# A selective scan cut from halves to quarters, and the batch edges of a long cross-attention rearranged

### Which function is being tuned?

```python
def _selective_scan(u, A_log, D_skip, W_dt, b_dt, W_B, W_C):      # layer 0
    A = -jnp.exp(A_log)                       # 128 x 16 states
    dt = jax.nn.softplus(u @ W_dt + b_dt)
    Bt = u @ W_B
    Ct = u @ W_C
    def step(h, inp):
        dt_t, B_t, C_t, u_t = inp
        dA = jnp.exp(dt_t[..., None] * A)
        h = dA * h + (dt_t * u_t)[..., None] * B_t[:, None, :]
        y = jnp.einsum('bdn,bn->bd', h, C_t)
        return (h, y)
...
# layer 1, cross-attention over the context
    k = jnp.einsum('bsd,de->bse', key, Wk)
    kh = jnp.einsum('bsd,dh->bsh', k, wk_h) + bk_h
...
# layer 3, cross-attention: 16 heads of 64, 2048 context rows and one null key a batch
    k = jnp.concatenate([nk, k], axis=2)
    v = jnp.concatenate([nv, v], axis=2)
    q = l2norm(q) * q_scale
    k = l2norm(k) * k_scale
    sim = jnp.einsum('bhid,bhjd->bhij', q, k) * SCALE
    attn = jax.nn.softmax(sim.astype(jnp.float32), axis=-1).astype(sim.dtype)
    out = jnp.einsum('bhij,bhjd->bhid', attn, v)
    out = out.transpose(0, 2, 1, 3).reshape(b, -1, INNER)
    out = out @ Wout
```

### Which lines change?

The scan goes in four quarters of four states; B and C are first made once, as rows (four matmuls into four groups of 32 partitions, kept as `BC`), and each state is spread from 32 partitions of `BC`, four states from the four groups. The products by C overwrite the states, so their additions may come after the next quarter's spreads. One batch of masked attention's keys is made in each quarter. In layer 3 the null scores of all batches come first; the sums over the keys are four matmuls of 512 columns into four groups of partitions, a ScalarE copy and four transposes; the gathered context is copied out bank by bank, two by ScalarE and two by VectorE; VectorE's finishing steps of a batch each come one tile later. The diff, cut (left out: the moved places in the arena, renamed semaphores, GpSimd's four cuts of the decay, the packed weights):

```diff
-        DBU = ARENA[:, 9472:9472 + 4096]
-        HS = ARENA[:, 13568:13568 + 4096]
+        DBU = ARENA[:, 9472:9472 + 2048]
+        HS = ARENA[:, 11520:11520 + 4096]
+        BC = ARENA[:, 4736:4736 + 512]
...
+            def context_keys_act(b):
+                nc.scalar.wait_ge(sem("context_keys"), AC.due("context_keys"))
+                act(KT[:, b, :], bank(3), ACT.Identity, bias=w("l1x_bkh"))\
+                    .then_inc(sem("context_keys_kept"), AC.sends("context_keys_kept"))
+
+            for q in range(4):
+                due = AC.due("l0a_scan", lag=2)
+                if due is not None:
+                    nc.scalar.wait_ge(sem("l0a_scan"), due)
+                for n in range(4):
+                    at = (q % 2 * 4 + n) * 512
+                    last = act(DA[:, at:at + 512], DT, ACT.Exp, scale=ANEG[:, q * 4 + n:q * 4 + n + 1])
                 last.then_inc(sem("l0a_decay"), AC.sends("l0a_decay"))
-
-            
-            nc.scalar.wait_ge(sem("x_ready"), AC.due("x_ready", n=2))
-            for b in range(B):
-                nc.scalar.wait_ge(sem("context_keys"), AC.due("context_keys"))
-                act(KT[:, b, :], bank(1 + b % 2), ACT.Identity, bias=w("l1x_bkh"))\
-                    .then_inc(sem("context_keys_kept"), AC.sends("context_keys_kept"))
+                if q:
+                    context_keys_act(q - 1)
+            context_keys_act(B - 1)
...
+            def keep_sums():
+
+                nc.scalar.wait_ge(sem("l3x_l"), AC.due("l3x_l", n=2, lag=1))
+                act(HT[:, :], bank(SUM_BANK), ACT.Copy).then_inc(sem("l3x_l_rows"), AC.sends("l3x_l_rows"))
+
+            def keep_z(c):
+
+                act(ZS[:, c * 512:(c + 1) * 512], bank(4 + c), ACT.Copy).then_inc(sem("l3x_z_kept"), AC.sends("l3x_z_kept"))
...
+                for c in range(2):
+                    nc.scalar.wait_ge(sem("l3x_z"), AC.due("l3x_z"))
+                    keep_z(c)
+                AC.due("l3x_z")
                 if b + 1 < B:
...
+            nc.vector.wait_ge(sem("l0a_product"), DV.due("l0a_product"))
+            ve.tensor_copy(BC, bank(4)).then_inc(sem("l0a_u"), DV.sends("l0a_u"))
...
-            for half in range(2):
-                for n in range(8):
+            for q in range(4):
+                half = slice(q % 2 * 2048, (q % 2 + 1) * 2048)
+                for n in range(4):
+                    at = n * 512
                     nc.vector.wait_ge(sem("l0a_bc"), DV.due("l0a_bc"))
-                    if half:
-                        nc.vector.wait_ge(sem("l0a_added"), DV.due("l0a_added"))
-                    ve.tensor_tensor(DBU[:, n * 512:(n + 1) * 512], bank(SPREAD_BANKS[(n + half * 16) % 6]), DTU, ALU.mult)\
+                    ve.tensor_tensor(DBU[:, at:at + 512], bank(SPREAD_BANKS[(q * 8 + n) % 6]), DTU, ALU.mult)\
                         .then_inc(sem("l0a_bc_taken"), DV.sends("l0a_bc_taken"))
                 nc.vector.wait_ge(sem("l0a_bc_taken"), DV.sent("l0a_bc_taken"))
                 nc.vector.wait_ge(sem("l0a_decay_cut"), DV.due("l0a_decay_cut"))
-                ve.tensor_tensor_scan(HS, DA, DBU, 0.0, ALU.mult, ALU.add).then_inc(sem("l0a_scan"), DV.sends("l0a_scan"))
+                if q >= 2:
+                    nc.vector.wait_ge(sem("l0a_added"), 4 * (q - 1))
+                ve.tensor_tensor_scan(HS[:, half], DA[:, half], DBU, 0.0, ALU.mult, ALU.add)\
+                    .then_inc(sem("l0a_scan"), DV.sends("l0a_scan"))
                 nc.vector.wait_ge(sem("l0a_scan"), DV.sent("l0a_scan"))
-                for n in range(8):
+                for n in range(4):
+                    at = (q % 2 * 4 + n) * 512
                     nc.vector.wait_ge(sem("l0a_bc"), DV.due("l0a_bc"))
-                    ve.tensor_tensor(DBU[:, n * 512:(n + 1) * 512], HS[:, n * 512:(n + 1) * 512],
-                                     bank(SPREAD_BANKS[(n + 8 + half * 16) % 6]), ALU.mult)\
+                    ve.tensor_tensor(HS[:, at:at + 512], HS[:, at:at + 512], bank(SPREAD_BANKS[(q * 8 + 4 + n) % 6]), ALU.mult)\
                         .then_inc(sem("l0a_bc_taken"), DV.sends("l0a_bc_taken"))
-            nc.vector.wait_ge(sem("l0a_added"), DV.due("l0a_added", n=8))
+            nc.vector.wait_ge(sem("l0a_added"), DV.due("l0a_added", n=16))
...
+            def keep_z(b):
+                nc.vector.wait_ge(sem("l3x_z"), DV.due("l3x_z", n=3))
+                ve.tensor_copy(ZS[:, 1024:1536], bank(6)).then_inc(sem("l3x_dve_kept"), DV.sends("l3x_dve_kept"))
...
+                nc.vector.wait_ge(sem("l3x_l"), DV.due("l3x_l", n=2))
+                sums = bank(SUM_BANK if b < B - 1 else 1).rearrange("p (i c w) -> p c i w", i=4, w=32)[:, :, :, 0]
+                ve.tensor_tensor(ln.rearrange("p (c i) -> p c i", c=4), sums,
+                                 PN[:, b * H:(b + 1) * H].rearrange("p (c i) -> p c i", c=4), ALU.add)\
...
+                null_scores(b)
+            for b in range(B):
                 for k in range(DEEP):
                     scale(b, k, k)
-                    if b and k == 1:
+                    if b and k == 0:
+                        keep_z(b - 1)
+                    if b and k == 2:
                         finish_sums(b - 1)
-                    if b and k == 2:
+                    if b and k == 3:
                         finish_values()
-                    if k == 3:
-                        null_scores(b)
                 with DV.loop(TILE_GROUPS - 1, made=[("l3x_scores_taken", 16)],
                              seen=[("l3x_scores", 16), ("l3x_gathered", 4), ("l3x_summed", 4)]) as i:
                     for k in range(DEEP):
                         scale(b, k, DEEP * i + (DEEP + k))
                 if b:
                     finish_out(b - 1)
+            keep_z(B - 1)
...
+            for j in range(4):
+                last = mm(PSUM[32 * j:32 * j + 32, 4, :], w("l0a_WBC"), U, start=True, stop=True)
+            last.then_inc(sem("l0a_product"), PE.sends("l0a_product"))
+
             def spread(k):
 
-                name, n = ("l0a_WB", "l0a_WC")[k // 8 % 2], k // 16 * 8 + k % 8
+                n = k // 4 % 2 * N + k // 8 * 4 + k % 4
                 due = PE.due("l0a_bc_taken", lag=6)
                 if due is not None:
                     nc.tensor.wait_ge(sem("l0a_bc_taken"), due)
-                mm(bank(SPREAD_BANKS[k % 6]), w(name)[:, n:n + 1].broadcast_to([P, P]), U, start=True, stop=True)\
-                    .then_inc(sem("l0a_bc"), PE.sends("l0a_bc"))
-
-            def add_state(half, n):
-
-                nc.tensor.wait_ge(sem("l0a_bc_taken"), 16 * half + 8 + n + 1)
-                mm(bank(1), ident, DBU[:, n * 512:(n + 1) * 512], start=half == 0 and n == 0,
-                    stop=half == 1 and n == 7, skip_group_check=True)\
+                r = 32 * (k % 4)
+                mm(bank(SPREAD_BANKS[k % 6]), ident[r:r + 32, r + n:r + n + 1].broadcast_to([32, P]), BC[r:r + 32, :],
+                   start=True, stop=True).then_inc(sem("l0a_bc"), PE.sends("l0a_bc"))
+
+            def add_state(q, n):
+
+                nc.tensor.wait_ge(sem("l0a_bc_taken"), 8 * q + 4 + n + 1)
+                at = (q % 2 * 4 + n) * 512
+                mm(bank(1), ident, HS[:, at:at + 512], start=q == 0 and n == 0, stop=q == 3 and n == 3, skip_group_check=True)\
                     .then_inc(sem("l0a_added"), PE.sends("l0a_added"))
 
-
-            for half in range(2):
-                for k in range(22 * half, 16 * half + 14):
-                    spread(k)
-                for n in range(8):
-                    add_state(half, n)
-                    if 16 * half + 14 + n < 32:
-                        spread(16 * half + 14 + n)
+            def context_keys_pe(b):
+                due = PE.due("context_keys_kept", lag=1)
+                if due is not None:
+                    nc.tensor.wait_ge(sem("context_keys_kept"), due)
+                for c in range(4):
+                    at = b * S + c * 512
+                    last = mm(PSUM[32 * c:32 * c + 32, 3, :], FOLDED, CT[:, at:at + 512], start=True, stop=True)
+                last.then_inc(sem("context_keys"), PE.sends("context_keys"))
+
+            nc.tensor.wait_ge(sem("l0a_u"), PE.due("l0a_u"))
+            nc.tensor.wait_ge(sem("l1x_product_kept"), PE.due("l1x_product_kept"))
+            for k in range(8):
+                spread(k)
+            context_keys_pe(0)
+            for q in range(4):
+                if q < 3:
+                    for n in range(4):
+                        spread(8 * (q + 1) + n)
+                for n in range(4):
+                    add_state(q, n)
+                if q < 3:
+                    for n in range(4):
+                        spread(8 * (q + 1) + 4 + n)
+                    context_keys_pe(q + 1)
...
+            def finish_sums(b, at):
+                nc.tensor.wait_ge(sem("l3x_summed"), PE.due("l3x_summed", n=KEY_TILES))
+                due = PE.due("l3x_out_kept", lag=1)
+                if due is not None:
```

(92 more changed lines are left out.)

### What does the profiler show before the change?

How to read it: one execution, slowest core, us unless ns; L and a number is a source line. 1 busy time by engine, 2 the same in 40 slices (tenths; PEclk the granted TensorE clock), 3 DMA queues, 4 the chain that set the end, 5 groups by cost and what they waited for, 6 DMA issues and landing times.

```text
span 1304.6 us, 12999 instructions
## 1 busy us (share of the span) xinstructions
PE 1125.1 (86%) x4766; PEld 639.2 (49%) x4766; DVE 615.9 (47%) x1049; ACT 425.2 (33%) x586; POOL 312.4 (24%) x93
## 2 busy tenths in 40 slices
PE   6996779966999967774969999999999999998558
PEld 4664335734666624543846444544454445445434
DVE  3886763244688842224442433443444444332345
ACT  3664404314555540331225332223223232232011
POOL 0000000000000000000001666646645663665000
PEclk9998799967799975885889999999989998998569
DMA  8100000030000020041000000000000000000100
GB/s 353 72 1 1 0 1 1 1 129 1 1 1 1 1 97 0 1 168 74 1 1 1 21 20 17 17 16 17 20 13 17 20 20 12 17 20 1 70 1 9
DMA packets 21366, 40.15 MB, mean 31 GB/s; under 512 B 2496, under 2 KB 18880, under 8 KB 19648
## 3 DMA queue, kind: packets, MB, share of 16 engines
q1 hardware_dynamic: 21312, 39.41, 8.1%
HBM read 39.14 MB, written 0.26 MB: 30 GB/s over the span
## 4 chain that ended last, share of the span: by engine, by line
PE 52%; DVE 6%; ACT 5%; issue 1%; POOL 1%; POOLq 0%; DVEq 0%
PE PSUM L1928 16%; PE PSUM L1932 16%; PE PSUM L1478 1%; PE PSUM L2038 1%; PE PSUM L1957 1%; PE PSUM L1963 1%; PE PSUM L1513 1%; PE PSUM L1842 1%; ACT ARENA L682 1%; PE PSUM L1898 1%; ACT ARENA L597 1%; PE PSUM L1428 1%; POOL RSTD L366 1%; PE PSUM L1976 1%; PE PSUM L2052 1%
## 5 line engine op out<-in xcount | busy, mean ns | idle before, releaser
L422 POOL TENSOR_TENSOR ARENA<-ARENA 128x2048 f32<-128x2048 f32 x64 | 288.7, 4511 | 196.3 <-ACT ARENA L682 196.3
L1287 DVE TENSOR_TENSOR ARENA<-PSUM,RK 128x512 f32<-128x512 f32 x256 | 175.4, 690 | 272.6 <-PE PSUM L1928 271.0
L1928 PE MATMUL PSUM<-ARENA,CK 128*128 128x512 f32 x512 | 258.4, 608 | 5.1 <-DVE ARENA L1287 4.3
L1932 PE MATMUL PSUM<-ARENA,CK 128*128 128x512 f32 x512 | 254.0, 599 | 5.8 <-ACT ARENA L704 3.7
L682 ACT ACTIVATE ARENA<-ARENA,CK 128x2048 f32<-128x2048 f32 x64 | 128.2, 2002 | 350.0 <-DVE ARENA L1287 350.0
L1932 PEld LDWEIGHTS PSUM<-ARENA,CK 128*128 128x128 f32 x512 | 97.4, 191 | 132.3 <-issue 112.3
L1928 PEld LDWEIGHTS PSUM<-ARENA,CK 128*128 128x128 f32 x512 | 97.9, 195 | 127.7 <-issue 98.4
L366 POOL TENSOR_TENSOR RSTD<-VE,MHALF 128x4 f32<-128x4 f32 x15 | 15.1, 1009 | 542.4 <-DVE VE L750 542.4
L1446 PE MATMUL PSUM<-WK,CT 128*128 128x512 f32 x256 | 124.1, 607 | 0.0
L452 ACT ACTIVATE SQ<-PSUM 128x512 f32<-128x512 f32 x128 | 76.2, 597 | 67.3 <-PE PSUM L1446 59.5
L771 DVE TENSOR_REDUCE RK<-SQ 128x8 f32<-128x512 f32 x128 | 84.8, 682 | 14.1 <-ACT SQ L452 12.0
(11 more groups left out here) (386 smaller groups left out, 1403.5 us busy)
## 6 DMA issues: line engine op xcount, KB each, us to landing
CT<-in_ctxT SPq DMA_DIRECT2D x4, 1024.0 KB, 9.7
CK<-in_l0f_experts SPq DMA_DIRECT2D x1, 4096.0 KB, 22.6
CK<-in_ctxk SPq DMA_DIRECT2D x1, 4096.0 KB, 12.2
ARENA<-in_l2f_experts SPq DMA_DIRECT2D x2, 2048.0 KB, 8.5
CK<-in_ctxT SPq DMA_DIRECT2D x64, 64.0 KB, 1.8
CK<-in_ctxr SPq DMA_DIRECT2D x64, 64.0 KB, 1.9
ARENA<-in_l2f_experts SPq DMA_DIRECT2D x1, 3072.0 KB, 14.3
WB<-in_wb SPq DMA_DIRECT2D x1, 2802.5 KB, 11.1
```

The costliest lines, as they stand in the source:

```text
L422: nc.gpsimd.tensor_tensor(LS[b % 2], LS[b % 2], PR[:, k % 2, :], ALU.add)\
L1287: ve.tensor_tensor(PR[:, k % 2, c * 512:(c + 1) * 512].rearrange("p (j n) -> p j n", j=4), PSUM[:, c % 2, :].rearrange("p (j n) -> p j n", ...
L1928: mm(bank(c % 2), CTT[:, k, :], qpb[:, b, c * 512:(c + 1) * 512], start=True, stop=True)\
L1932: return mm(bank(4 + c), CKT[:, k, :], PR[:, k % 2, c * 512:(c + 1) * 512], start=first, stop=final, skip_group_check=True)
```

### What were the times without the change?

| what | us |
|---|---|
| median of 3 runs | 1304.03 (1300.39 to 1306.56) |
| profiled execution, its time / its span | 1306.4 / 1304.6 |
| TensorE busy, whole span | 1125.1 (86%) |
| VectorE / ScalarE / GpSimd busy | 615.9 / 425.2 / 312.4 |
| score matmuls of layer 3 (L1928), 512 records | 258.4 busy, 5.1 idle before them |
| gather matmuls of layer 3 (L1932), 512 records | 254.0 busy, 5.8 idle before them |
| layer 0's scan: first product by B starts / bank of sums read | 139.88 / 193.03 |
| layer 3's first score matmul / last gather copied out | 704.53 / 1198.86 |

### What did the forecast say?

VectorE was taken to bound the scan and TensorE layer 3. Savings of 8 us in the scan, 1.5 from the keys and about 13.5 in layer 3 made 23 us, giving 1281 us, range 1271 to 1292.

### Did it help?

Change in run time: -2.5%.

The changed kernel takes 1270.01 us (median of 4 runs, 1268.34 to 1270.91) beside 1302.39 us for the kernel before in the same comparison: ratio 0.9746, 95% interval 0.9717 to 0.9775, or 32.4 us less (29.3 to 36.9 by the interval). The profiled execution took 1269.5 us, its span is 1267.7 us.

A forecast was written before the change was run, and what follows sets the result against it.

The forecast's parts named there:

- The time for an edge: Layer 3's batch edges: waits, sums, clock, last batch and null scores, less a VectorE loss, save about 13.5 us.
- The clock behind the one-column sums: Layer 3 edges: TensorE's clock drops for some 3 us in two of three batches; avoiding it saves 3.5 us.
- Wide sums and transposes: Layer 3 edges: about 1.8 us replaces 3.63 of one-column matmuls, and 1.24 of wait goes; terms 3.7 and 5.5 us.
- Behind the last batch: End of layer 3: 1.97 us of wait and 6.29 of sums at half clock become about 5, saving 3.3.
- VectorE's later finishing steps: Layer 3: VectorE's last step, one tile later, stands before the turn; about 1 us lost in each of three batches.
- Null scores ahead of the batches: Layer 3: the null scores were hidden already; making them first gains 0.5 us.
- The scan: Scan, first product to reading of the sums: VectorE needs 9.7 us a quarter; 53.2 us becomes 45, 8 saved.
- The last additions: End of the scan: about 4 us of additions stand behind VectorE's four quarters of 39 us, making 43.
- the 2 us added for further waits: Scan stage: 45 us was taken where quarters and last additions came to 43 us.
- the four spreads must overlap: Scan: TensorE's 11.6 us a quarter with spreads one by one falls well under VectorE's 9.7 if four overlap.
- The keys: Layer 1's masked-attention keys, 5.28 us behind the block: moving them into the scan saves 1.5 us.
- The other side: Scan: TensorE, with gaps in every quarter, stays at half clock; stage about 89 us, kernel 1325; slower had chance 0.03.

### Why was the prediction wrong?

The main cause of the measured 32.4 us is the new form and place of the sums over the keys at layer 3's batch edges. With nothing but four wide matmuls, made while TensorE waited for the copy of the gathered context, and their transposes in place of the 16 one-column matmuls, the kernel before took 1279.42 us beside 1305.38, 26.0 us less, and layer 3's cross-attention fell from 517.7 to 492.3 us; the whole change has 492.1. The scan's part alone gave 10.9 us. How much of the 26.0 is the form of the sums and how much their place in the wait was not separated.

**Direction: right.** Faster was forecast, with a chance of 0.93, 1281 us in a range of 1271 to 1292. The measured 1270.01 us lies just below the range, 11 us under the forecast. By the traces, layer 3 gave 12.1 us more than forecast and the scan 3.9 more, while the moved keys gave 3.1 less, which brought the total nearer to the forecast than its terms are.

**The time for an edge: the step that failed.** The prediction took 13.5 us for layer 3 out of the waits, the sums, the clock and a loss by VectorE; it measured 25.6. The clock, the waits and the sums were the right mechanisms with wrong sizes; VectorE's loss was a mechanism that did not show. The first four points make up the 12.1 us, with 4.1, 2.1, 2.9 and 3.0 us:

- The clock behind the one-column sums was taken as a drop in two of three batches, worth 3.5 us. The tile behind them took 8.72, 9.68 and 9.77 us before and 6.87 after, at all three edges: 7.6 us. The one-column matmuls bring the drop with them: put back into the changed kernel, where no gather waits for a copy, they left tiles of 9.97, 8.65 and 8.65 us behind them.
- Wide sums and transposes were put at 1.8 us an edge, beside 1.24 us of wait for the copied banks that would go. The transposes took 0.44 us where the one-column matmuls had taken 3.49 to 4.12 (10.3 us for three edges), and the wide matmuls, 1.0 us, stood in the old wait and filled it (0.3 us less from scores to gathers, and not 1.24). Together 11.3 us, 9.2 were forecast.
- Behind the last batch 3.3 us were forecast and 6.2 measured: 4.9 from the last gathers to the reading of the sums (12.10 to 7.17 us), and 1.2 more because the values matmuls ran partly at full clock.
- VectorE's later finishing steps were to cost 1 us in each batch, 3 in all. They cost nothing: TensorE's wait for VectorE moved from a score matmul (1.42 us) to the output's transposes (1.46 us). The prediction had counted the new wait and left the old one, which went, out of the sum.
- Null scores ahead of the batches: 0.5 us forecast, 0.5 measured up to the first edge.

**The scan: right in kind, too small.** 8 us were forecast for the stage from the first product to the reading of the sums, and 11.85 measured (53.15 to 41.30). VectorE does set the pace, with 9.5, 10.9, 9.4 and 9.5 us a quarter against 9.7 forecast, 39.3 us in all against 39. The last additions left 2.0 us and not 4, since they start beside the last products, and the 2 us added for further waits did not come: the one long wait, 1.6 us, lies inside the 39.3. That the four spreads must overlap for this was a condition of the forecast: with full-height spreads the stage took 45.5 us. The Trainium skill, page "TensorEngine Tiling (Array Packing)", section Key Properties, says that different tiles of the array can load weights and multiply in parallel; the trace agrees for four tiles of 32 rows: four spreads took 1.07 us from their start to the next matmul, and one full-height spread 0.86 us by the same measure.

**The keys: wrong.** Moving the keys' matmuls from behind the block into the scan was to save 1.5 us. The tokens are turned 2.2 us earlier, but the 5.28 us of matmuls had run just ahead of the feed-forward part, and its first 16 records took 10.2 us at a clock of 0.73 in place of 7.8 at 1.00; with the matmuls ahead of them, at 0.50 in place of 1.00, that is 3.8 us lost. With the keys put back, the way from the scan's first product to the first expert's second product is 1.3 us shorter, and the kernel takes 1269.22 us, the same within its interval. The Trainium skill, page "TensorE: Matmul & The Clock Gate", section "What's actually happening", says that "the default state is throttled, and activity releases the throttle"; the 1.00 with the keys' matmuls just ahead and the 0.73 without them agree with it.

**The other side** (half clock throughout the scan, 1325 us) did not come. The clock did fall, to a mean of 0.79 in the stage, but VectorE set the pace: the stage took 41.3 us, of which VectorE was busy 37.3.

### What carries over to other kernels?

Price a chain of many tiny matmuls by the stretch behind it as well as by its own time, and look at the granted clock of the next full-width tile at every edge, not at a mean over the stage: here the own time of the one-column sums was 11.7 us at three edges, and the slower tiles behind them cost another 7.6. When work stands between two blocks, moving it away may take the clock with it, so compare up to the end of the next dense stretch. And work that has to be done at an edge is cheapest where TensorE waits anyway: the wide sums filled the wait for the copied banks, after which splitting the copy brought nothing.

### What did the runs show of the hardware that was not expected?

- With the one-column sums put back into the changed kernel, 32 one-column matmul records ran back to back for 3.4 us at a clock of 1.00 (second edge, TensorE busy 3.40 of 3.40), and the granted clock was 0.80 over the next tile; behind the 32 records of 64 columns that followed, as long and as dense (3.50 us), it stayed at 1.00.
- Four matmuls of 512 columns into four groups of 32 output partitions took 1.00 us together at full clock, from their start to that of the next matmul, hardly more than the 0.86 us of a single full one.
- With spreads that overlap, TensorE had more gaps and a mean clock of 0.79 in the scan stage, against 0.99 with full-height spreads; the stage was still 4.2 us shorter.
